# LN deviations and gating values of a Mamba and mixture-of-experts kernel read from PSUM, softplus maximum split over GpSimd and ScalarE, with new work orders

## The diff under test

- `of_token` (3 values per token), `first_choice` and `rank` move from SBUF into 35 spare columns of `ps_b`, a PSUM tensor. Gating's operations are the same ones, but each that had two large SBUF inputs now has one in SBUF and one in PSUM. `rank` is copied there once.
- ScalarE writes the reciprocal deviation of both layer norms back into the bank of `ps_job` that held the variance; `un` and `eun` on VectorE read it from there, and the bank is taken when they are done, where before it was taken at the Ln.
- For the last three groups of softplus (two units each) the maximum and the total leave VectorE: max(log - margin, series) + positive becomes relu((log - series) - margin) on GpSimd (`excess`) and ScalarE (`relu`), and then GpSimd adds series + positive and the sum of both (`total`).
- The tables of all engines are ordered anew, GATING_AT too.

The diff at its core (the rest is the tables' other lines and semaphores):

```diff
-    "gate_w": [P, EXPERTS], "gate_b": [CT, CHUNKS, EXPERTS], "rank": [CT, CHUNKS, EXPERTS],
+    "gate_w": [P, EXPERTS], "gate_b": [CT, CHUNKS, EXPERTS], "rank": [CT, EXPERTS],
...
+    'pool': [('series', 2), ('excess', 2)],
...
+        10: [('dt', 4), ('dt', 5), ('bc', 4), ('bc', 5), ('out', 0)],
+        12: [('ecen', 0), ('dt', 6), ('evar', 0)],
+        13: [('dt', 7), ('sum', 2), ('bc', 6)],
+        15: [('logit', 0)],
+        17: [('bc', 7), ('hid', 0, 0), ('sum', 3)],
+        18: [('hid', 0, 1), ('hid', 0, 2), ('hid', 0, 3), ('hid', 0, 4), ('hid', 0, 5), ('out', 1), ('hid', 0, 6),
+            ('hid', 0, 7)],
+        19: [('ecen', 1), ('exp', 0, 0)],
+        20: [('evar', 1), ('sum', 4)],
...
+    'act': {
+        0: [('relu', 2)],
+        1: [('var', 2), ('bc', 3)],
+        3: [('var', 3), ('z', 0), ('z', 1), ('z', 2)],
+        4: [('z', 3), ('x', 4), ('x', 5), ('z', 4), ('x', 6), ('x', 7), ('z', 5), ('z', 6), ('z', 7)],
+        6: [('dt', 4), ('dt', 5), ('bc', 4), ('softplus', 3), ('bc', 5)],
+        7: [('add', 0)],
+        10: [('ecen', 0), ('relu', 3), ('dt', 6), ('dt', 7), ('evar', 0)],
+        13: [('softplus', 4), ('bc', 6)],
+        18: [('relu', 4), ('bc', 7), ('exps', 0), ('hid', 0, 0), ('hid', 0, 1), ('hid', 0, 2), ('hid', 0, 3), ('hid', 0, 4),
...
-        (0, 1): [("prelu", 1)], (1, 3): [("du", 1)], (3, 1): [("delta", 2), ("un", 2)], (5, 3): [("un", 3)],
-        (7, 1): [("gate", 0)], (11, 0): [("gate", 1), ("delta", 3)], (14, 1): [("gate", 2)], (14, 3): [("eun", 0)],
-        (17, 3): [("delta", 4)], (18, 1): [("gate", 3)], (22, 0): [("eun", 1)], (22, 1): [("prod", 0, 0)],
...
+        (7, 2): [('gate', 0)],
+        (9, 3): [('gate', 1)],
+        (13, 3): [('eun', 0)],
+        (15, 3): [('gate', 2)],
+        (18, 0): [('gate', 3)],
+        (22, 1): [('prod', 0, 0)],
+        (22, 2): [('eun', 1)],
+        (22, 3): [('prod', 0, 1), ('gate', 4)],
...
+    'pool': {
+        0: [('total', 2)],
+        3: [('du', 2)],
+        10: [('series', 3), ('excess', 3), ('total', 3)],
+        13: [('du', 3), ('series', 4), ('excess', 4)],
+        15: [('total', 4)],
+        21: [('du', 4)],
...
-GATING_AT = {0: (62, 76), 1: (95, 111), 2: (122, 151)}
+GATING_AT = {0: (68, 85), 1: (93, 111), 2: (121, 150)}
...
+        spare = ps_b[0:CT, NG * T:NG * T + CHUNKS + EXPERTS + CHUNKS * EXPERTS]
+        of_token = spare[:, 0:CHUNKS]
+        rank = spare[:, CHUNKS:CHUNKS + EXPERTS].unsqueeze(1).to_broadcast([CT, CHUNKS, EXPERTS])
+        first_choice = spare[:, CHUNKS + EXPERTS:].rearrange("p (c e) -> p c e", c=CHUNKS)
...
                 elif kind == "cen":
                     wait_job(act, entry)
-                    wait(act, un_ready, n - 1)
+                    if n > 1:
+                        wait_taken(act, ("var", n - 2))
                     act.activation(sq[:, n % 2], bank(entry)[:, 0:TP], ACT.Square).then_inc(sq_ready, 1)
                     take(entry, cen[:, n % 2])
                 elif kind == "var":
                     table(NATURAL)
-                    take(entry, rstd[:, n % 2], ACT.Ln, bias=col("eps_ln"))
-                    wait_taken(act, entry)
-                    act.activation(rstd[:, n % 2], rstd[:, n % 2], ACT.Exp, scale=-0.5).then_inc(rstd_ready, 1)
+                    wait_job(act, entry)
+                    variance = bank(entry)[:, 0:TP]
+                    act.activation(rstd[:, n % 2], variance, ACT.Ln, bias=col("eps_ln")).then_inc(log_var_made, 1)
+                    act.wait_ge(log_var_made, n + 1)
+                    act.activation(variance, rstd[:, n % 2], ACT.Exp, scale=-0.5).then_inc(rstd_ready, 1)
...
+                elif kind == "relu":
+                    at = pieces(n)
+                    act.wait_ge(excess_made, n - AWAITED + 1)
+                    act.activation(delta[:, at], delta[:, at], ACT.Relu, bias=col("minus_margin")).then_inc(log_ready, 1)
...
                 elif kind == "ecen":
                     wait_job(act, entry)
-                    act.wait_ge(un_ready, CLIPS)
-                    wait(act, eun_ready, n)
+                    wait_taken(act, ("var", CLIPS - 1))
+                    if n:
+                        wait_taken(act, ("evar", n - 1))
                     act.activation(sq[:, 0, 0:T], bank(entry)[:, 0:T], ACT.Square).then_inc(esq_ready, 1)
                     take(entry, cen[:, 0, 0:T])
                 elif kind == "evar":
                     table(NATURAL)
-                    take(entry, rstd[:, 0, 0:T], ACT.Ln, bias=col("eps_ln"))
-                    wait_taken(act, entry)
-                    act.activation(rstd[:, 0, 0:T], rstd[:, 0, 0:T], ACT.Exp, scale=-0.5).then_inc(erstd_ready, 1)
+                    wait_job(act, entry)
+                    variance = bank(entry)[:, 0:T]
+                    act.activation(rstd[:, 0, 0:T], variance, ACT.Ln, bias=col("eps_ln")).then_inc(elog_var_made, 1)
+                    act.wait_ge(elog_var_made, n + 1)
+                    act.activation(variance, rstd[:, 0, 0:T], ACT.Exp, scale=-0.5).then_inc(erstd_ready, 1)
...
                     v.wait_ge(rstd_ready, n + 1)
-                    v.tensor_tensor(un[:, n, PAD - SHIFT:PAD + T], cen[:, n % 2], rstd[:, n % 2], ALU.mult).then_inc(un_ready, 1)
+                    v.tensor_tensor(un[:, n, PAD - SHIFT:PAD + T], cen[:, n % 2], bank(("var", n))[:, 0:TP], ALU.mult)\
+                     .then_inc(taken(("var", n)), 1)
...
                 elif kind == "delta":
 
                     at = pieces(n)
-                    if n < AWAITED:
-
-                        v.wait_ge(abs_ready, n + 1)
-                        v.tensor_scalar(positive_part[:, at], bank(("dt", n))[:, 0:T].unsqueeze(1), col("dt_b", n), 0.0, ALU.add, ALU.max)\
-                         .then_inc(taken(("dt", n)), 1)
-                        v.wait_ge(exp_ready, n + 1)
-                        v.tensor_scalar(series[:, at], exp_part[:, at], -0.5, 1.0, ALU.mult, ALU.add).then_inc(half_ready, 1)
-                        v.wait_ge(half_ready, n + 1)
-                        v.tensor_tensor(series[:, at], exp_part[:, at], series[:, at], ALU.mult).then_inc(series_ready, 1)
+                    v.wait_ge(abs_ready, n + 1)
+                    v.tensor_scalar(positive_part[:, at], bank(("dt", n))[:, 0:T].unsqueeze(1), col("dt_b", n), 0.0, ALU.add, ALU.max)\
+                     .then_inc(taken(("dt", n)), 1)
+                    v.wait_ge(exp_ready, n + 1)
+                    v.tensor_scalar(series[:, at], exp_part[:, at], -0.5, 1.0, ALU.mult, ALU.add).then_inc(half_ready, 1)
+                    v.wait_ge(half_ready, n + 1)
+                    v.tensor_tensor(series[:, at], exp_part[:, at], series[:, at], ALU.mult).then_inc(series_ready, 1)
                     v.wait_ge(log_made, n + 1)
                     v.wait_ge(series_ready, n + 1)
                     v.scalar_tensor_tensor(delta[:, at], delta[:, at], -LOG_MARGIN, series[:, at], ALU.add, ALU.max)\
                      .then_inc(log_ready, 1)
-                    if n < AWAITED:
-                        v.wait_ge(log_ready, n + 1)
-                        v.tensor_tensor(delta[:, at], delta[:, at], positive_part[:, at], ALU.add).then_inc(dl_ready, 1)
+                    v.wait_ge(log_ready, n + 1)
+                    v.tensor_tensor(delta[:, at], delta[:, at], positive_part[:, at], ALU.add).then_inc(dl_ready, 1)
...
-                    v.tensor_tensor(eun[:], cen[:, 0, 0:T], rstd[:, 0, 0:T], ALU.mult).then_inc(eun_ready, 1)
+                    v.tensor_tensor(eun[:], cen[:, 0, 0:T], bank(("evar", n))[:, 0:T], ALU.mult).then_inc(taken(("evar", n)), 1)
...
-                wide = of_token[:].unsqueeze(2).to_broadcast([CT, CHUNKS, EXPERTS])
+                wide = of_token.unsqueeze(2).to_broadcast([CT, CHUNKS, EXPERTS])
...
                 if i in (1, 4, 7, 10):
-                    ins = v.tensor_reduce(of_token[:], {1: logits, 4: candidate, 7: second_choice, 10: candidate}[i][:], AX.X, ALU.max)
+                    ins = v.tensor_reduce(of_token, {1: logits, 4: candidate, 7: second_choice, 10: candidate}[i][:], AX.X, ALU.max)
                 elif i == 2:
                     ins = v.tensor_tensor(logits[:], logits[:], wide, ALU.subtract)
                 elif i == 3:
-                    ins = v.scalar_tensor_tensor(candidate[:], logits[:], 0.0, w["rank"][:], ALU.is_equal, ALU.mult)
+                    ins = v.scalar_tensor_tensor(candidate[:], logits[:], 0.0, rank, ALU.is_equal, ALU.mult)
                 elif i in (5, 11):
-                    ins = v.tensor_tensor({5: first_choice, 11: second_choice}[i][:], candidate[:], wide, ALU.is_equal)
+                    ins = v.tensor_tensor(first_choice if i == 5 else second_choice[:], candidate[:], wide, ALU.is_equal)
                 elif i == 6:
-                    ins = v.scalar_tensor_tensor(second_choice[:], first_choice[:], -BELOW_ALL, logits[:], ALU.mult, ALU.add)
```

(145 more changed lines are left out.)

## The computation

```python
h = prelu(clip_norm(depthwise_conv(x, w, stride=2) + b) * gamma + beta)
h = h + 0.5 * (mamba_f(ln(h)) + reverse(mamba_b(reverse(ln(h)))))
h = h + moe(ln(h))

def mamba(u):                       # 128 inner channels, 16 states each
    x, z = split(u @ in_w.T);  x = silu(causal_conv4(x) + conv_b)
    dt, B, C = split(x @ xproj_w.T)
    delta = softplus(dt @ dt_w.T + dt_b)
    # per token t: state = exp(delta*A) * state + (delta*x) * B;  y = sum(state * C)
    return ((y + x * D) * silu(z)) @ out_w.T

def moe(u):                         # 8 experts of 128 hidden units, the 2 best of each token
    probs = softmax(u @ gate_w + gate_b)
    cw = probs where among the two largest (lowest index first), else 0
    return sum_e cw[:, e] * (gelu(u @ W1[e] + b1[e]) @ W2[e] + b2[e])
```

## The kernel as it stood

| | |
|---|---|
| time, median of 3 runs | 299.77 us (298.77 to 299.85) |
| profiled execution, slowest of 8 cores | span 298.0 us |
| spans of the eight cores | 293.7 to 298.0 us |
| VectorE (DVE) busy | 235.3 us (79%), 288 instructions |
| TensorE (PE) busy | 224.5 us (75%) |
| ScalarE (ACT) busy | 157.1 us (53%) |
| GpSimd (POOL) busy | 136.1 us (46%) |
| mean granted TensorE clock, core 7 | 0.805 |

### One profiled run, no edit

One profiled execution on the slowest core, in us unless ns is written; L12 is line 12 of the kernel. 1 busy time (PEld: TensorE's weight loads), 2 busy tenths in 40 slices (PEclk: granted clock), 3 DMA queues, 4 the chain that ended last, 5 costly groups with the idle time before them and its releaser, 6 DMA issues.

```text
span 298.0 us, 2960 instructions; the slowest of 8 cores (293.7 to 298.0 us)
## 1 busy us (share of the span) xinstructions
PE 224.5 (75%) x884; PEld 126.2 (42%) x884; DVE 235.3 (79%) x288; ACT 157.1 (53%) x282; POOL 136.1 (46%) x60
## 2 busy tenths in 40 slices
PE   0798598615697866938737993796968998799995
PEld 0764154202343312312213462652443955438784
DVE  0435689929959999999999999999999899602343
ACT  2226759469286788696325592444590335006450
POOL 0400004784637595777544964494475196001300
PEclk9999859958599986775865996569778867789797
DMA  6500386746970641990731469027000000000000
GB/s 121 153 0 0 66 180 149 158 141 162 172 141 0 139 80 61 189 210 8 158 63 60 94 115 195 2 73 136 13 0 1 1 2 13 0 0 2 0 13 13
DMA packets 17215, 22.98 MB, mean 77 GB/s; under 512 B 2276, under 2 KB 16208, under 8 KB 17200
## 3 DMA queue, kind: packets, MB, share of 16 engines
q1 hardware_dynamic: 16912, 22.64, 35.7%
q10 hardware_dynamic: 288, 0.16, 0.3%
HBM read 20.49 MB, written 2.30 MB: 76 GB/s over the span
## 4 chain that ended last, share of the span: by engine, by line
DVE 35%; PE 29%; issue 20%; DMA 8%; ACT 4%; SPq 3%; DVEq 0%; ACTq 0%
PE ps_job L466 18%; DVE states L1025 13%; DVE ps_b L1012 7%; PE ps_y L466 6%; PE ps_b L466 3%; DMA w_dtw<-in_dtw 2%; DMA delta_scratch<-delta 2%; PE ps_du L466 2%; DVE logits L965 2%; DMA bc_scratch<-bc 2%; DMA drep<-delta_scratch 2%; SPq L432 2%; DVE second_choice L971 1%; DVE delta L877 1%; ACT dec L799 1%
## 5 line engine op out<-in xcount | busy, mean ns | idle before, releaser
L1093 POOL TENSOR_TENSOR states<-states,bcrep 128x1500 f32<-128x1500 f32 (+1 forms) x32 | 107.2, 3352 | 99.5 <-DVE states L1025 99.4
L1025 DVE TENSOR_TENSOR_SCAN states<-dec,ps_b 128x750 f32<-128x750 f32 x64 | 106.9, 1697 | 3.0 <-PE ps_y L466 3.0
L799 ACT ACTIVATE dec<-drep,decay 128x374 f32<-128x374 f32 x112 | 57.9, 594 | 23.6 <-DVE states L1025 17.3
L1012 DVE TENSOR_TENSOR ps_b<-ps_du,bcrep 128x750 f32<-128x750 f32 x64 | 57.8, 929 | 0.7 <-DMA bcrep<-bc_scratch 0.7
L466 PE MATMUL ps_du<-du,w_sel_d 128*128 128x375 f32 x64 | 35.4, 646 | 16.9 <-DVE ps_b L1012 15.3
L466 PE MATMUL ps_job<-eun,w_w 128*128 128x375 f32 x64 | 35.3, 692 | 10.4 <-ACT hidden L682 4.8
L682 ACT ACTIVATE hidden<-ps_job,w_cols 128x375 f32<-128x375 f32 x32 | 18.2, 574 | 42.2 <-PE ps_job L466 42.0
L466 PE MATMUL ps_job<-w_w,hidden 128*125 128x64 f32 x144 | 27.7, 356 | 4.9 <-DVE x_or_prod L908 4.9
L466 PEld LDWEIGHTS ps_job<-w_w,hidden 128*125 128x125 f32 x144 | 27.4, 276 | 8.7 <-issue 7.8
L466 PE MATMUL ps_y<-states,w_sum_n 128*32 128x375 f32 x256 | 25.5, 545 | 3.8 <-POOL states L1093 3.8
L466 PEld LDWEIGHTS ps_du<-du,w_sel_d 128*128 128x128 f32 x64 | 13.0, 239 | 32.0 <-issue 30.7
(11 more groups left out here) (126 smaller groups left out, 287.6 us busy)
## 6 DMA issues: line engine op xcount, KB each, us to landing
bcrep<-bc_scratch SPq DMA_DIRECT2D x28, 375.0 KB, 7.3
drep<-delta_scratch SPq DMA_DIRECT2D x28, 187.5 KB, 5.0
bcrep<-bc_scratch SPq DMA_DIRECT2D x8, 187.5 KB, 5.4
delta_scratch<-delta SPq DMA_DIRECT2D x3, 375.0 KB, 2.4
x_or_prod<-in_x SPq DMA_DIRECT2D x2, 375.0 KB, 6.9
w_w<-in_w SPq DMA_DIRECT2D x1, 512.0 KB, 5.6
delta_scratch<-delta SPq DMA_DIRECT2D x2, 187.5 KB, 7.1
out<-result SPq DMA_DIRECT2D x4, 93.8 KB
```

Source lines behind the costliest of these rows:

```text
L799: ins = act.activation(dec[:, step % DEC_SLOTS, k * T + 1:k * T + T], drep[:, n % 2, g, seg(r)], ACT.Exp, scale=decay[:, 1, at:at + 1])
L1012: v.tensor_tensor(ps_b[:, part].rearrange("p (a b) -> p a b", b=T), ps_du[:, step % 2, 0:T].unsqueeze(1).to_broadcast([P, NG // 2, T]), bc ...
L1025: v.tensor_tensor_scan(states[:, step % ST_SLOTS].rearrange(flat)[:, part][:, order], dec[:, step % DEC_SLOTS, r + i * half:r + i * half + ...
L1093: g.tensor_tensor(states[:, step % ST_SLOTS, part], states[:, step % ST_SLOTS, part], bcrep[:, n % 2, 1, part], ALU.mult)\
```

## Forecast, written ahead of the run

The prediction took VectorE to bound the scan loop; gating, eun and the softplus maximum would take about 27.5 us off it, 60% of that, 17 us, reaching the end: 283 us, range 275 to 291.

## On the chip

Change in run time: -6.3%.

The changed kernel takes 280.49 us (279.53 to 283.85, 5 runs) against 299.77 us (5 runs beside it): ratio 0.937, 95% interval 0.934 to 0.941. Three of the five runs fell in a slower state that a chip sometimes shows, and the ratio is that of the fast runs alone (280.31 and 279.53 us).

A forecast was written before the change was run, and what follows sets the result against it.

The forecast's parts named there:

- VectorE sets the pace of the scan loop: Scan loop, 110 to 250 us: VectorE busy 40.00 of 40 us in both listed stretches, so what leaves it shortens the loop.
- Long gating operations are VectorE waiting for GpSimd's 128x1500 product when both inputs lie in SBUF: Gating on VectorE: logits 2010 ns and candidate by rank 2908 should take about 170 ns with one input in PSUM.
- What gating removes: Gating on VectorE: 5.5 us from logits, 5.4 from candidate by rank, about 10 more from the other inflated forms.
- 60% of what leaves VectorE reaches the end: Whole kernel: of about 27.5 us leaving VectorE, 17 us shortens the time, as TensorE's idle time and the tail limit it.
- The softplus maximum leaves VectorE, and GpSimd and ScalarE have room: Softplus: moving the maximum takes 4.2 us off VectorE; GpSimd and ScalarE have room for what they get.
- `eun` from PSUM saves 2.5 us: Layer norm on VectorE: reading the deviation from PSUM cuts eun from 1397 ns to about 550, 2.5 us in all.
- Held banks could stall TensorE: Banks held for eun, with the new orders, stall TensorE's replication of the drive in several steps; slower was given 0.03.
- The feared 302 us: Time if held banks stall TensorE and eat the whole gain, the strongest way to the other side; slower 0.03.
- TensorE as the next limit: Scan loop: TensorE idle 12.7 us from 110 to 150 but 5.7 from 190 to 230; a shorter loop pushes side jobs against that.

## Looking back

### Why the prediction was right in time, and where its steps were off

The main cause of the measured 6.3% (ratio 0.937; 299.77 to 280.49 us) is that gating's short VectorE operations no longer wait for GpSimd. With only gating's three tensors moved to PSUM, everything else and every order as before, the kernel took 281.01 us against 298.42, ratio 0.942 (0.939 to 0.945). The whole change has 0.937 (0.934 to 0.941), and the two intervals overlap. With only that part undone in the changed kernel the time was 296.04 us, ratio 0.990. The forecast time, 283 us, lies 2.5 us from the measured one; how it was added up held less well.

- **VectorE sets the pace of the scan loop: right.** It was busy 40.00 of 40 us from 110 to 150 us and from 190 to 230, and idle only 0.9 us between 110 and 250 us (before one of the experts' products, a group that the forecast overlooked in calling every group free of idle time). Moving gating alone took 22.2 us off its busy time and 17.4 us off the kernel's time. With the whole change, on core 0 the last scan starts at 230.9 us instead of 252.1, 21.2 of the 22.0 us by which that core's span fell.
- **Long gating operations are VectorE waiting for GpSimd's 128x1500 product when both inputs lie in SBUF: right, and shown in two ways.** With the second input in PSUM, `logits` minus maximum took 168 ns on the mean instead of 2010. With inputs left in SBUF and GpSimd's product cut to 8 of 375 columns, `candidate` by `rank` took 172 ns instead of 2908, and the kernel took 278.13 us against 298.42. In the trace of before such an operation starts at 138.72 us during a product and ends at 141.42; the product ends at 141.38. The Trainium skill, page "SBUF — State Buffer", section "Who interferes with whom", says that VectorE with two SBUF inputs contends with a GpSimd instruction that reads SBUF, and that the order of issue decides which of the two blocks. The trace agrees: `first_choice`, which starts 0.22 us before a product, takes 0.15 us.
- **What gating removes: right in size.** 20.9 us was the sum from 110 to 250 us; over the span VectorE's busy time fell by 22.2 us with gating alone moved.
- **60% of what leaves VectorE reaches the end: near, but only by luck of the parts.** The forecast took 17 of 27.5 us; measured were 19.3 us for 29.5 us less busy. But gating passed on far more of its share, 17.4 us of time for 22.2 us of VectorE, and the rest, some 7 us of VectorE's work, passed on nothing that can be told from zero once its own costs (the next points) are counted.
- **The softplus maximum leaves VectorE, and GpSimd and ScalarE have room: the step that failed.** Shares of busy time showed room, but each engine works in its fixed order, and the decays wait for the result. With the maximum moved under the old orders, the kernel took 284.36 us, 3.3 more than gating alone. GpSimd stood 11.65 us for ScalarE's `relu`, but the time was lost later, in two steps that took 13.4 to 18.0 us on the eight cores instead of 10.7: the decays waited 4.9 to 7.0 us for the late copy of delta (`drep`), the deviation for `eun` stood behind them, and `eun` then took 3.06 us beside a GpSimd product instead of 0.52 us (core 5). The Trainium skill, page "Perfetto Trace Analysis", section "Optimizing Scalar/DVE Operations", warns that moving work between VectorE and GpSimd might not help because they share a read port. The 2.5 us more of `eun` fit that warning; the waits for the longer chain, some 3 us on the same core, are another matter.
- **`eun` from PSUM saves 2.5 us: right for `eun`, but `un`, which changed in the same way, was left out of the sum.** In the changed kernel putting both deviations back in SBUF costs some 5 us (285.05 us, ratio 0.955 against 0.937). There, from 66 to 235 us, two `un` take 2.35 us on the mean and three `eun` 1.33, against 0.54 each: 3.6 and 2.4 us.
- **Held banks could stall TensorE: real, and the reason for the new orders.** All new code under the old orders took 287.20 us (ratio 0.962); TensorE stood 9.6 us in one wait for `un`. The new orders bring the ratio from 0.962 to 0.937, some 7 us. So under the old orders the softplus split cost 3.3 us and the layer norms in held banks some 2.4 us more (ratio 0.954 to 0.962), and the new orders take it back: the parts other than gating sum to about nothing. The feared 302 us, the whole gain gone, did not come even under the old orders.
- **TensorE as the next limit: seen in the trace, not tested.** From 190 to 230 us it was busy 36.90 of 40 us after (core 2), 34.29 before (core 7), and VectorE 32.74 instead of 40.00.

Left open: whether the softplus split pays at all in the new orders, as it was not taken back alone there, and what new orders would add to gating in PSUM alone.

### What to carry to other kernels

When an operation of 24 columns takes 2 us, compare its end with GpSimd's running operation. If they end together and both inputs lie in SBUF, put one small input in spare PSUM columns; here the operation became 0.17 us with no other change. Do that part alone first: moving work to an engine with idle share, or keeping a PSUM bank until a later reader, can cost as much as it saves until the orders are redone, and share of busy time does not show it. If the pace-setting engine has no idle time at all, most of its saved time reaches the end (here 17.4 of 22.2 us), until the next engine fills up.

### What the runs showed of the hardware that was not expected

- VectorE's waits for GpSimd are recorded as busy time of the operation, not as idle: about 22 of the 235.3 us counted as busy were gating's waiting, by what went when gating alone was moved. The idle column beside those groups was 0.0.
- The size of the waiting operation does not matter, only what is left of GpSimd's: in the kernel before, one operation of 24 columns took up to 3.33 us, `eun` with 375 up to 3.15 us.
- Which operation is long depends on its place. With gating back in SBUF under the new orders, `logits` took 152 ns and `weight` 1417 ns on the mean from 110 to 230 us, where before `logits` had 2010 and `weight` 150.
- The scan, with its decays in SBUF and its drive in PSUM, kept 1.70 us beside full GpSimd products and beside nearly none alike (1696 to 1708 ns on the mean in all the kernels whose scan rows were read).
